# Attention B: where the causal mask of the row maxima is added

## The chip, the cores and the metric

One Trainium2 chip, one core of it. The metric is the device time of one execution of the whole program, in microseconds (us). The program is a small hybrid model of eight stages that run one after the other in one launch: attention A, gated MLP, attention B, gated MLP, a linear recurrence, a mixture of experts, a delta rule, and the mixture of experts again.

## The reference

Only attention B is touched. With S = 1024 tokens, 4 sequences, 16 heads of 8 channels, and one key and one value head shared by all query heads:

```python
latent = x @ Wc_down
q = (latent @ Wq_up).reshape(Bsz, Tlen, N_HEAD, HEAD_DIM)
kv = latent @ Wkv_up
k, v = (kv[..., :HEAD_DIM], kv[..., HEAD_DIM:])
scale = 1.0 / np.sqrt(HEAD_DIM)
att = jnp.einsum('bthd,bsd->bhts', q, k) * scale
att = jnp.where(causal[None, None], att, -jnp.inf)
att = jax.nn.softmax(att, axis=-1)
y = jnp.einsum('bhts,bsd->bthd', att, v).reshape(Bsz, Tlen, C)
return y @ Wc_proj
```

The softmax needs, for each query of each head, the maximum of its scores over the keys up to its own position. The kernel computes these maxima in a pass of their own ("row maxima") and takes them off the scores before the exponential.

## The kernel before, in words

The core of attention B is `attend_shared` (L1079 on). It makes 16 iterations, each for one sequence and a group of four heads (4 x 4 = 16). In iteration `it` four things run side by side, on queues whose order is written out by hand:

- Scores of iteration `it` (and the first block of the next), keys on the partitions: `make_scores` on TensorE, in nine blocks of 2 x 1024 columns, two halves each. The diagonal blocks get their mask by a product of the identity with the table `neg_kq` (L1183). This part is not changed.
- Their exponentials on ScalarE (L1301), and the sums of values on TensorE (`sum_values`, L1236), nine per iteration.
- Row maxima for iteration `it + 2`, queries on the partitions: `make_rows` on TensorE, `maxima` on VectorE. There are 36 units per iteration. The first eight, c = 0 to 7 (`c < TB`), are the near ones: the diagonal block of 128 queries by 128 keys of each of the four heads, side by side in 512 columns (L1199). A fifth product of 512 columns, identity times `neg_qk`, adds -1e30 where the key is later than the query (L1201). VectorE then takes four maxima in one reduction (L1336). The other 28 units are far: keys wholly before the queries, no mask, one or two products (L1208) and one or two reductions (L1343).
- The maxima of iteration `it + 1`: when all units are reduced, VectorE takes the maximum over the parts, M (L1348); TensorE turns M so that the queries lie along the free axis (`turn`, L1216); VectorE negates it (`neg`, L1353) and splits it into three bfloat16 parts (`split`, L1353 to L1360); SyncE writes them to memory and loads them back as three more rows of the queries (L1130 to L1133), so that the product of scores subtracts the maximum by itself.

Units go through `rows`, three slots of 512 columns in PSUM (NR = 3, unit c in slot c % 3). TensorE makes unit c only when VectorE has read unit c - 3 (`s_read`, L1196); VectorE reads it when TensorE has made it (`s_rows`, L1334). Slot 2 also takes the turned M: so units 0 and 1 stand ahead of the split, and TensorE may not make unit 2 before `neg` has been read out of that slot (`turned_is_read`, L1218, called at L1253). On VectorE the order of one iteration is: units 0 and 1, split, units 2 to 35, M.

On TensorE the calls of `make_rows` are dealt out by `some_rows` between the halves of the scores and the sums of values; the queue is in order, so a unit that has to wait for its slot holds up the scores and sums behind it. The row maxima run two iterations ahead: for iterations 0 and 1 they are made ahead of the loop with nothing beside them, the loop's 14 first iterations make those of 2 to 15, and the last two iterations make none.

The tables `ident`, `neg_kq` and `neg_qk` are loaded in float32 and turned to bfloat16 once, at the start of the program (L292).

Of the kernel before, what the change touches and what calls it, by code (L numbers as in the profile page):

```python
# [10 lines left out]
ALU = mybir.AluOpType  # L11
ACT = mybir.ActivationFunctionType
AX_X = mybir.AxisListType.X

P = 128
# [16 lines left out]
LOWEST = -3.0e38  # L32
# [188 lines left out]
def load_x(nc, x_in, consts, X, XnT, C, GWT, w_gate, w_up, w_down):  # L221

    scale = float(np.float32(1.0 / 127.0))
    tables = [n for n in consts if n in C]
    with Stage(nc, "load") as st:
# [6 lines left out]
        ident = st.sem("ident")  # L232
# [43 lines left out]
        @block.vector  # L276
        def _(dve):
            for g in range(NG):
                dve.wait_ge(s_x[g], 16)
                tail.stats(dve, g)  # L280
                tail.shift(dve, g)
                if g:
                    tail.invert(dve, g - 1)
                    tail.centre(dve, g - 1)
            tail.invert(dve, NG - 1)
            tail.centre(dve, NG - 1)
            dve.wait_ge(s_w, 48)
            for k in range(3):
                dve.tensor_scalar(wide[:, k, :, :], raw[:, k, :, :], scale, None, ALU.mult).then_inc(s_wide, 1)
            dve.wait_ge(ident, 16)  # L290
            dve.wait_ge(done, 16 * (len(tables) - 1))
            for name in ("ident", "neg_kq", "neg_qk"):  # L292
                dve.tensor_copy(C[f"{name}_b"][:, :], C[name][:, :]).then_inc(cast, 1)


# [762 lines left out]
NUNIT = TB + 4 * len(FAR_ROWS)  # L1058
# [20 lines left out]
def attend_shared(nc, name, V, OT, C, scale, load, nload, mx):  # L1079


    with Stage(nc, name) as st:
        Q = st.sb("Q", [QC + PARTS, 2, 4, S], BF16)
        K = st.sb("K", [QC + PARTS, 2, 1, S], BF16)
        Qm = st.sb("Qm", [QC, 2, 4, S], BF16)
        Km = st.sb("Km", [QC, 2, 1, S], BF16)
# [2 lines left out]
        Vs = st.sb("Vs", [P, 2, TB, 32])  # L1089
        top = st.sb("top", [P, 4, TB, 3])  # L1090
        M = st.sb("M", [P, 4 * TB])
        neg = st.sb("neg", [4 * TB, P])
        rest = st.sb("rest", [4 * TB, P])
        parts = st.sb("parts", [4 * TB, PARTS, P], BF16)
# [2 lines left out]
        NR = 3  # L1097
        rows = st.ps("rows", [P, NR, GW])
# [8 lines left out]
        s_ot = st.sem("ot")  # L1107
        s_rows = st.sem("rows")
        s_read = st.sem("read")
        s_top = st.sem("top")  # L1110
        s_turned = st.sem("turned")
        s_split = st.sem("split")
# [59 lines left out]
        def _(pe):  # L1172
            def four(table):
                return table[:, :].rearrange("p (a n) -> p a n", a=1).to_broadcast([P, 4, P])
# [19 lines left out]
            def make_rows(it, u, c):  # L1194

                pe.wait_ge(s_read, it * NUNIT + (c + 1))  # L1196
                if c < TB:
                    for j in range(4):
                        pe.matmul(rows[:, c % NR, j * P:(j + 1) * P], Qm[:, u, j, c * P:(c + 1) * P],  # L1199
                                  Km[:, u, 0, c * P:(c + 1) * P], start=(j == 0), stop=False, skip_group_check=True)  # L1200
                    mm = pe.matmul(rows[:, c % NR, :], C["ident_b"][:, :], four(C["neg_qk_b"]), start=False,  # L1201
                                   stop=True, skip_group_check=True)
                else:
                    j, unit = (c - TB) % 4, FAR_ROWS[(c - TB) // 4]
                    at = 0
                    for qb, kb, n in unit:
                        end = at + n * P
                        mm = pe.matmul(rows[:, c % NR, at:end], Qm[:, u, j, qb * P:(qb + 1) * P],  # L1208
                                       Km[:, u, 0, kb * P:(kb + n) * P], start=True, stop=True)
                        at = end  # L1210
                mm.then_inc(s_rows, 1)
# [117 lines left out]
        def _(dve):  # L1329
            def maxima(it, units):  # L1330
                if units[0] == 0:
                    dve.wait_ge(s_top, it + 1)
                for c in units:
                    dve.wait_ge(s_rows, it * NUNIT + (c + 1))  # L1334
                    if c < TB:
                        ins = dve.reduce_max(top[:, :, c, 0], rows[:, c % NR, :].rearrange("p (j n) -> p j n", j=4),  # L1336
                                             AX_X)
                    else:
                        j, unit = (c - TB) % 4, FAR_ROWS[(c - TB) // 4]
                        at = 0  # L1340
                        for qb, kb, n in unit:
                            end = at + n * P
                            ins = dve.reduce_max(top[:, j, qb, kb // 4 + 1:kb // 4 + 2], rows[:, c % NR, at:end], AX_X)  # L1343
                            at = end
                    ins.then_inc(s_read, 1)
                if units[-1] == NUNIT - 1:
                    dve.wait_ge(s_read, it * NUNIT + (NUNIT + NR))
                    dve.reduce_max(M[:, :], top[:, :, :, :].rearrange("p j k b -> p (j k) b"), AX_X).then_inc(s_top, 1)  # L1348

# [1180 lines left out]
def build(nc, I, consts, out):  # L2530
    with ExitStack() as ctx:
        X = ctx.enter_context(nc.sbuf_tensor("X", [P, NT, D], F32))
        C = {n: ctx.enter_context(nc.sbuf_tensor(f"c_{n}", list(a.shape), F32)) for n, a in consts.items()
             if n not in ("turn_c", "turn_s")}
        XnT = ctx.enter_context(nc.sbuf_tensor("XnT", [P, TOK], F32))
        for n in ("ident", "neg_kq", "neg_qk"):
            C[f"{n}_b"] = ctx.enter_context(nc.sbuf_tensor(f"c_{n}_b", [P, P], BF16))
        gate_ctx = ctx.enter_context(ExitStack())
        GWT = GateWeights(nc, gate_ctx)
# [46 lines left out]
```

## Time and profile before

| | us |
|---|---|
| median of 3 runs | 2183.29 |
| lowest to highest | 2182.9 to 2191.57 |
| profiled execution, its own time | 2182.73 |
| its span in the trace | 2180.9 |
| TensorE busy in the span | 1885.7 (86%) |
| VectorE busy | 1439.9 (66%) |
| ScalarE busy | 1039.3 (48%) |

The span is that of the instructions in the trace; the execution's own time has 1.8 us around it. The core stage of attention B lies between about 643 us (first row unit) and 1177 us (last sum of values). Busy time of TensorE counts matrix products, whose ends are modelled; weight loads are listed apart as PEld. Where two instructions of one engine overlap in the trace, the second starts before the end shown for the first, so that the distance of starts tells the pace and not the duration.

### The profile page before, as it was taken

The page shows a single profiled execution, that of the slowest core. Times are in us where ns is not written, and L with a number is a line of the kernel's source. Part 1 is how long each engine was busy: PE and PEld are TensorE (multiplying, and loading weights), DVE is VectorE, ACT ScalarE, POOL GpSimd, SP SyncE. Part 2 cuts the span into 40 slices and gives each one's busy share as a digit, 9 for nine tenths or more (in the row PEclk, how much of TensorE's full clock was granted, in tenths as well). Part 3 has the DMA queues.
Part 4 walks back from the last instruction along what each step waited for, and adds up shares of the span by engine and source line. Part 5 has one row for each costly group of instructions (what it writes and reads, how often), then busy time and mean ns, then how long its engine had stood idle before and what let it go on. Part 6 is the DMA issues. An engine that isn't in the chain of part 4 may idle for free. (4 is left out here: it accounts for less than half of the span.)

```text
span 2180.9 us, 42557 instructions
## 1 busy us (share of the span) xinstructions
PE 1885.7 (86%) x15254; PEld 1162.9 (53%) x15254; DVE 1439.9 (66%) x3231; ACT 1039.3 (48%) x1441; POOL 507.7 (23%) x458
## 2 busy tenths in 40 slices
PE   5489998988859999999998786799996899679998
PEld 3244434455523444444444554577663899567776
DVE  5267777764438888888872446688784664657787
ACT  2178888844331656565566435233334332423333
POOL 0100000000230000000000020366864425126666
PEclk9789999998875999999999898899997999879999
DMA  4400000000042133223310001000000000000000
GB/s 108 99 19 14 22 16 20 15 3 1 2 100 52 37 53 52 45 44 55 55 30 2 1 2 40 1 1 1 1 1 11 1 1 1 1 1 11 11 11 11
DMA packets 47801, 51.89 MB, mean 24 GB/s; under 512 B 12284, under 2 KB 30860, under 8 KB 47636
## 3 DMA queue, kind: packets, MB, share of 16 engines
q1 hardware_dynamic: 45872, 50.19, 11.7%
q8 instruction: 68, 1.11, 0.2%
q14 instruction: 49, 0.40, 0.1%
q10 hardware_dynamic: 1812, 0.18, 0.1%
HBM read 37.63 MB, written 12.71 MB: 23 GB/s over the span
## 5 line engine op out<-in xcount | busy, mean ns | idle before, releaser
L1862 POOL TENSOR_TENSOR X<-X,moe_part 128x512 f32<-128x512 f32 x256 | 324.8, 1269 | 208.7 <-DVE moe_part L1817 207.1
L1301 ACT ACTIVATE attn2s_Pr<-attn2s_scores 128x1024 f32<-128x1024 f32 x288 | 282.4, 1022 | 177.7 <-PE attn2s_scores L1189 120.1
L1343 DVE TENSOR_REDUCE attn2s_top<-attn2s_rows 128x1 f32<-128x512 f32 (+3 forms) x640 | 298.3, 526 | 54.4 <-PE attn2s_rows L1208 52.9
L1730 PEld LDWEIGHTS moe_y<-experts_w2T,moe_glu 128*128 128x128 f32 x2048 | 268.0, 192 | 121.5 <-issue 119.0
L733 ACT ACTIVATE attn0s_Pr<-attn0s_scores 128x1024 f32<-128x1024 f32 x288 | 279.2, 1022 | 65.6 <-PE attn0s_scores L667 65.5
L1787 ACT ACTIVATE moe_glu<-moe_limited 128x512 f32<-128x512 f32 x256 | 160.7, 629 | 265.7 <-DVE moe_limited L1808 265.7
L1721 PE MATMUL moe_h<-XnT,experts_w1T 128*128 128x512 f32 x512 | 266.9, 604 | 22.8 <-PEq L54 22.8
L1730 PE MATMUL moe_y<-experts_w2T,moe_glu 128*128 128x128 f32 x2048 | 269.3, 275 | 0.5 <-ACT moe_glu L1787 0.5
L1808 DVE TENSOR_SCALAR moe_limited<-moe_h,experts_b 128x512 f32<-128x512 f32 x256 | 192.1, 750 | 70.9 <-PE moe_h L1721 69.9
L667 PE MATMUL attn0s_scores<-attn0s_Q,attn0s_K 32*128 32x128 f32 (+3 forms) x2304 | 169.3, 409 | 58.3 <-ACT attn0s_Pr L733 24.1
L751 DVE TENSOR_SCALAR attn0s_Pr<-attn0s_Pr 128x1024 f32<-128x1024 f32 x224 | 155.5, 694 | 67.0 <-ACT attn0s_Pr L733 64.5
L1817 DVE TENSOR_TENSOR moe_part<-moe_y,routes 128x512 f32<-128x512 f32 x256 | 176.9, 691 | 34.2 <-PE moe_y L1730 1.7
L1208 PE MATMUL attn2s_rows<-attn2s_Km,attn2s_Qm 72*128 72x512 bf16 (+3 forms) x640 | 169.8, 334 | 3.8 <-DVE attn2s_top L1343 2.1
L667 PEld LDWEIGHTS attn0s_scores<-attn0s_Q,attn0s_K 32*128 32x128 f32 x2304 | 88.8, 190 | 150.1 <-ACT attn0s_Pr L733 116.4
L1236 PE MATMUL attn2s_summed<-attn2s_Pr,attn2s_Vs 128*32 128x128 f32 (+3 forms) x2304 | 166.2, 389 | 0.7 <-ACT attn2s_Pr L1301 0.7
L695 PE MATMUL attn0s_summed<-attn0s_Pr,attn0s_Vs 128*32 128x128 f32 (+3 forms) x2304 | 155.0, 388 | 1.0 <-DVE attn0s_Pr L751 1.0
L1189 PE MATMUL attn2s_scores<-attn2s_Q,attn2s_K 75*128 75x512 bf16 (+3 forms) x640 | 133.9, 317 | 1.6 <-ACT attn2s_Pr L1301 0.8
L1208 PEld LDWEIGHTS attn2s_rows<-attn2s_Km,attn2s_Qm 72*128 72x128 bf16 x640 | 53.8, 98 | 127.1 <-DVE attn2s_top L1343 83.6
L1169 POOL COPY attn2s_Vs<-attn_V 128x64 f32 x16 | 3.7, 236 | 497.6 <-PE attn2s_summed L1236 497.2
L1336 DVE TENSOR_REDUCE attn2s_top<-attn2s_rows 128x4 f32<-128x512 f32 x128 | 85.9, 690 | 45.8 <-PE attn2s_rows L1201 44.6
L749 DVE SCALAR_TENSOR_TENSOR attn0s_Pr<-attn0s_Pr,c_cap 128x1024 f32<-128x1024 f32 x64 | 75.5, 1222 | 39.4 <-ACT attn0s_Pr L733 39.4
L695 PEld LDWEIGHTS attn0s_summed<-attn0s_Pr,attn0s_Vs 128*32 128x32 f32 x2304 | 56.1, 110 | 76.9 <-DVE attn0s_Pr L751 42.9
(358 smaller groups left out, 2649.0 us busy)
## 6 DMA issues: line engine op xcount, KB each, us to landing
attn2s_Qm<-attn_qc SPq DMA_DIRECT2D x144, 64.0 KB
attn2s_Q<-attn_qc SPq DMA_DIRECT2D x144, 64.0 KB
attn0s_K<-attn_k SPq DMA_DIRECT2D x64, 48.0 KB
attn0s_Q<-attn_q SPq DMA_DIRECT2D x64, 48.0 KB
attn_qc<-attn2p_parts SPq DMA_DIRECT2D x8, 384.0 KB
attn2s_Km<-attn_kc SPq DMA_DIRECT2D x144, 16.0 KB
attn2s_K<-attn_kc SPq DMA_DIRECT2D x144, 16.0 KB
X<-in_L_attn_a_x_dram SPq DMA_DIRECT2D x8, 256.0 KB, 5.4
```

What stands on the lines that cost most here:

```text
L667: mm = pe.matmul(scores[:, half(n, j // 2), j % 2, at:at + w], K[rows, u, kb * P:(kb + 1) * P], Q[rows, u, q0:q0 + w], start=True, stop=True)
L695: mm = pe.matmul(summed[32 * j:32 * j + 32, q0 // GW, q0 % GW:q0 % GW + w], Vs[:, u, kb, j, :], Pr[:, n % NPR, j, at:at + w], start=(i in ...
L733: act.activation(Pr[:, n % NPR, 2 * h:2 * h + 2, :], scores[:, half(n, h), :, :], ACT.Exp, scale=scale).then_inc(s_exp, 1)
L1208: mm = pe.matmul(rows[:, c % NR, at:end], Qm[:, u, j, qb * P:(qb + 1) * P], Km[:, u, 0, kb * P:(kb + n) * P], start=True, stop=True)
L1236: mm = pe.matmul(summed[32 * j:32 * j + 32, q0 % GW:q0 % GW + w], Vs[:, u, kb, :], pr, start=(n == 0 and p in (0, LOW_SUMS)), stop=True, s ...
L1301: act.activation(Pr[:, (NB * u + i) % NPR, 2 * h:2 * h + 2, :], scores[:, h, :, :], ACT.Exp, scale=scale).then_inc(s_exp, 1)
L1343: ins = dve.reduce_max(top[:, j, qb, kb // 4 + 1:kb // 4 + 2], rows[:, c % NR, at:end], AX_X)
L1721: pe.matmul(h[:, n % 2, :], EX.w1T[:, e, :], XnT[:, g * GW:(g + 1) * GW], start=True, stop=True).then_inc(s_h, 1)
L1730: mm = pe.matmul(y[:, n % RING, i, :], glu[:, n % RING, i * P:(i + 1) * P], EX.w2T[:, e, :], start=True, stop=True)
L1808: dve.tensor_scalar(limited[:, n % RING, :], h[:, n % 2, :], EX.b1[:, n % E:n % E + 1], LIMIT, ALU.add, ALU.min).then_inc(s_lim, 1)
L1817: dve.tensor_tensor(part[:, n % RING, :, :], y[:, n % RING, :, :], r, ALU.mult).then_inc(s_part, 1)
L1862: pool.tensor_tensor(xt, xt, part[:, n % RING, :, :], ALU.add).then_inc(s_sum, 1)
```

## The change

The near units lose their mask product on TensorE; their four products are now four closed groups. VectorE reads each head's 128 columns in an operation of its own, which adds the float32 table `neg_qk`, writes the sum to a new buffer `masked`, and writes the maximum to `top`. As all near units write `masked`, VectorE waits for its own previous unit (`s_read` up to c + NR) ahead of each, and marks it with an increment of a new semaphore `s_near`. The bfloat16 copy of `neg_qk` goes.

```diff
-            for name in ("ident", "neg_kq", "neg_qk"):
+            for name in ("ident", "neg_kq"):
                 dve.tensor_copy(C[f"{name}_b"][:, :], C[name][:, :]).then_inc(cast, 1)
...
+        masked = st.sb("masked", [P, 4, P])
...
+        s_near = st.sem("near")
...
                     for j in range(4):
-                        pe.matmul(rows[:, c % NR, j * P:(j + 1) * P], Qm[:, u, j, c * P:(c + 1) * P],
-                                  Km[:, u, 0, c * P:(c + 1) * P], start=(j == 0), stop=False, skip_group_check=True)
-                    mm = pe.matmul(rows[:, c % NR, :], C["ident_b"][:, :], four(C["neg_qk_b"]), start=False,
-                                   stop=True, skip_group_check=True)
+                        mm = pe.matmul(rows[:, c % NR, j * P:(j + 1) * P], Qm[:, u, j, c * P:(c + 1) * P],
+                                       Km[:, u, 0, c * P:(c + 1) * P], start=True, stop=True)
...
                     dve.wait_ge(s_rows, it * NUNIT + (c + 1))
                     if c < TB:
-                        ins = dve.reduce_max(top[:, :, c, 0], rows[:, c % NR, :].rearrange("p (j n) -> p j n", j=4),
-                                             AX_X)
+                        dve.wait_ge(s_read, it * NUNIT + (c + NR))
+                        dve.sem_inc(s_near, 1)
+                        for j in range(4):
+                            ins = dve.tensor_tensor_reduce(out=masked[:, j, :], in0=rows[:, c % NR, j * P:(j + 1) * P],
+                                                           in1=C["neg_qk"][:, :], scale=1.0, scalar=LOWEST, op0=ALU.add,
+                                                           op1=ALU.max, accum_out=top[:, j, c, 0:1])
```

## Rows read from the trace of the kernel before

**Rows 1.** The page: busy time by engine, and the group of near reductions.
```profile
PE 1885.7 (86%) x15254; PEld 1162.9 (53%) x15254; DVE 1439.9 (66%) x3231; ACT 1039.3 (48%) x1441; POOL 507.7 (23%) x458
...
L1336 DVE TENSOR_REDUCE attn2s_top<-attn2s_rows 128x4 f32<-128x512 f32 x128 | 85.9, 690 | 45.8 <-PE attn2s_rows L1201 44.6
```

**Rows 2.** Busy time by windows: attention A's core, a pass ahead of B's loop, B's loop.
```profile
core 0: us, PE busy (x) PEld busy (x) DVE busy (x) ACT busy (x) POOL busy (x), PEclk, DMA share, GB/s
250.00:300.00 50.00, 45.01 (x677) 20.70 (x680) 36.94 (x48) 42.00 (x43) 1.74 (x2) 1.00 0.06 16
680.00:692.00 12.00, 11.51 (x31) 2.33 (x32) 12.00 (x29) 0.00 (x0) 0.00 (x0) 0.50 0.13 25
800.00:900.00 100.00, 97.09 (x901) 44.62 (x902) 81.66 (x172) 59.79 (x65) 0.71 (x3) 1.00 0.34 51
```

**Rows 3.** Timeline of VectorE, one iteration: start, us, engine, line, operation, count, idle before.
```profile
762.05 0.25 DVE L1348 TENSOR_REDUCE attn2s_M<-attn2s_top 128x32 f32<-128x96 f32 x1
762.70 1.29 DVE L1336 TENSOR_REDUCE attn2s_top<-attn2s_rows 128x4 f32<-128x512 f32 x2 [0.40 <-PE attn2s_rows L1201]
763.91 0.27 DVE L1353 TENSOR_SCALAR attn2s_neg<-attn2s_rows 32x128 f32<-32x128 f32 x1
...
765.48 1.29 DVE L1336 TENSOR_REDUCE attn2s_top<-attn2s_rows 128x4 f32<-128x512 f32 x2
...
793.48 0.25 DVE L1348 TENSOR_REDUCE attn2s_M<-attn2s_top 128x32 f32<-128x96 f32 x1
```

**Rows 4.** Timeline of TensorE, the near part of the same iteration.
```profile
762.38 0.27 PE L1216 MATMUL attn2s_rows<-c_ident,attn2s_M 128*32 128x128 f32 x1
...
764.31 0.39 PE L1199 MATMUL attn2s_rows<-attn2s_Km,attn2s_Qm 72*128 72x128 bf16 x4 [1.08 <-DVE attn2s_neg L1353]
...
766.54 0.38 PE L1201 MATMUL attn2s_rows<-c_neg_qk_b,c_ident_b 128*128 128x512 bf16 x1
766.76 0.60 PE L1189 MATMUL attn2s_scores<-attn2s_Q,attn2s_K 75*128 75x256 bf16 x4
767.20 0.39 PE L1199 MATMUL attn2s_rows<-attn2s_Km,attn2s_Qm 72*128 72x128 bf16 x4
...
768.52 0.40 PE L1199 MATMUL attn2s_rows<-attn2s_Km,attn2s_Qm 72*128 72x128 bf16 x4
...
769.42 0.40 PE L1199 MATMUL attn2s_rows<-attn2s_Km,attn2s_Qm 72*128 72x128 bf16 x4
...
770.75 0.38 PE L1208 MATMUL attn2s_rows<-attn2s_Km,attn2s_Qm 72*128 72x512 bf16 x1
...
772.73 0.61 PE L1208 MATMUL attn2s_rows<-attn2s_Km,attn2s_Qm 72*128 72x512 bf16 x2
...
773.61 0.38 PE L1208 MATMUL attn2s_rows<-attn2s_Km,attn2s_Qm 72*128 72x512 bf16 x1
```

**Rows 5.** Timeline of VectorE in the two passes ahead of the loop.
```profile
644.39 1.47 DVE L1336 TENSOR_REDUCE attn2s_top<-attn2s_rows 128x4 f32<-128x512 f32 x2 [18.46 <-PE attn2s_rows L1201]
...
650.08 17.60 DVE L1343 TENSOR_REDUCE attn2s_top<-attn2s_rows 128x1 f32<-128x512 f32 x40
...
670.11 1.37 DVE L1336 TENSOR_REDUCE attn2s_top<-attn2s_rows 128x4 f32<-128x512 f32 x2
...
676.20 16.08 DVE L1343 TENSOR_REDUCE attn2s_top<-attn2s_rows 128x1 f32<-128x512 f32 x35
```

**Rows 6.** VectorE, small operations: reductions of 128 columns by form, then timelines elsewhere.
```profile
L1343 DVE TENSOR_REDUCE attn2s_top<-attn2s_rows 128x1 f32<-128x128 f32 x128 | 36.2, 282 | 0.0
...
1363.28 0.29 DVE L1644 TENSOR_TENSOR route_gates<-route_logits,experts_gb 128x128 f32<-128x128 f32 x1 [3.12 <-PE route_logits L1628]
1363.49 0.62 DVE L1648 MAX8 route_best<-route_gates 128x8 f32<-128x16 f32 x7
...
1372.69 0.08 DVE L1659 MATCH_VALUE_LOAD route_rest_g<-route_best,route_gates 128x8 f32 x1
1372.76 0.17 DVE L1659 MATCH_REPLACE8 route_rest_g<-route_best,route_gates 128x24 f32<-128x24 f32 x1
```

More of the change, by code:

```diff
@@ L2535, in build @@
         XnT = ctx.enter_context(nc.sbuf_tensor("XnT", [P, TOK], F32))
-        for n in ("ident", "neg_kq", "neg_qk"):
+        for n in ("ident", "neg_kq"):
             C[f"{n}_b"] = ctx.enter_context(nc.sbuf_tensor(f"c_{n}_b", [P, P], BF16))
```

## The prediction

> **What bounds the kernel now.** I read the page first: TensorE is the busiest engine over the whole span [rows 1], but that is an average over eight stages, and the change touches one. So the second view is the busy time by windows. In the heart of Attention B's core stage (800 to 900 us) TensorE is busy 97% of the time at the full granted clock, VectorE 82%, ScalarE 60% [rows 2]. TensorE is the bound there, with VectorE close behind; an edit that takes from the first and gives to the second has 18 us in 100 to spend, if the work were spread evenly. It is not: all the edited units stand together, eight in a row at the head of each iteration. Hence the third view, the timelines of VectorE and TensorE over one iteration [rows 3, 4].
>
> An iteration is found by the final maximum M (L1348): it starts at 762.05 and again at 793.48 [rows 3], 31.4 us apart. VectorE then reads units 0 and 1 (from 762.70), makes `neg` at 763.91, finishes the split and reads unit 2 from 765.48 [rows 3]. TensorE turns M at 762.38, does one block of value sums, and then waits: the first product of unit 2 starts at 764.31 after 1.08 us idle, 0.13 us behind the end of `neg` (763.91 + 0.27) [rows 3, 4]. So from M to unit 2 VectorE already sets the end; behind it TensorE does (no other idle time in its rows [rows 4]). The stage's first 50 us are different again: two passes of row maxima run with nothing beside them, and VectorE goes through 40 far reductions with no idle time at all [rows 5].
>
> **The change part by part.** Times are counted from unit 2's first product (764.31), called t0; unit k is the k-th row unit, its slot in PSUM that of unit k-3.
>
> Removed on TensorE: 128 mask products, eight per iteration. One holds TensorE for 0.22 us (766.54 to 766.76) [rows 4]. Those of units 0 and 1 come off in front of the turn of M, which waits for VectorE's M (762.05 + 0.25, turn at 762.38) [rows 3, 4]: worth nothing. The six of units 2 to 7 are worth up to 6 x 0.22 = 1.32 us per iteration.
>
> Removed on VectorE: one reduction of 512 columns per near unit, 0.69 us with 0.61 to 0.65 us from start to start (the two from 762.70 take 1.29 together) [rows 1, 3].
>
> Added on VectorE: four fused operations of 128 columns per near unit (512 in all), and a wait for the previous unit's last operation with a semaphore increment behind it. No row shows this operation. Three numbers describe it: p from one start to the next, d the length of the last, g the gap before the next unit's first.
> - Dear end: a fused operation no cheaper than an addition of 128 columns and a maximum of 128 columns done apart. The addition takes 0.29 us and lets the next start after 0.21 (1363.28 to 1363.49), the maximum takes 0.28 and, with the same 0.07 to 0.08 us of overlap, 0.21 [rows 6]: p 0.42, d 0.49.
> - Cheap end: the addition alone, p 0.21, d 0.29 [rows 6].
> - Between them: the addition and a small second instruction that writes the maximum out. The small companions that come in pairs in this trace (value load and replace) follow each other after 0.07 us [rows 6]: p 0.21 + 0.08 = 0.29, d 0.36. I take this, since an accumulated value has to leave the engine in some way and the addition's row is the nearest in size and operands.
> - g: from the end of `neg` to the product that waits for it pass 0.13 us, and from the end of M (762.30) to unit 0 (762.70), with two waits and the loop's branch between, 0.40 [rows 3, 4]. A wait on the engine's own operation with no branch is nearer to the first: I take 0.12, between 0.04 and 0.2.
>
> The Trainium skill ("VectorE: DVE Perf Modes", section "Two Vector instructions with no wait between them") says that an operation which also writes out its accumulator is two instructions, the second an accumulator read; by that the price is the middle one, without it the cheap one. The same page ("Rules for kernel authors") speaks against this edit: fusing does not pay, the count of operations is what to keep low; here it rises from one to four per unit.
>
> One unit takes E = 3p + d = 1.23 us, and T = E + g = 1.35 us from unit to unit, against 0.65. What follows from it, per iteration:
> 1. M to t0. Two units take 2E + g - 0.08 (`neg` overlaps the unit before it, 762.70 + 1.29 against 763.91 [rows 3]) = 2.50 us instead of 1.21: t0 comes 1.29 us later, all of it added to TensorE's idle 1.08 us.
> 2. Behind t0. VectorE starts unit 2 at 1.17 (765.48) and ends it at 2.40, then one unit per 1.35: 3.75, 5.10, 6.45, 7.80, and unit 7 at 9.15; the first far unit (unchanged, 0.62) at 9.77. TensorE may start unit k 0.13 us behind the end of unit k-3. Unstalled it would start unit 5 at 767.20 - 764.31 - 3 x 0.22 = 2.23, unit 6 at 3.33, unit 7 at 4.01, unit 8 at 5.12, 10 at 7.10 and 11 (the second of the pair from 772.73) at 7.32 [rows 4]. Each of them finds its slot taken; the last, unit 11, starts at 9.77 + 0.13 = 9.90 instead of today's 8.64: +1.26. Unit 12 follows 0.66 later in today's order (773.61), by when unit 9 has been read: from there TensorE leads again, and the far part, bound by it today, keeps its length.
> 3. Together +2.55 us per iteration. In a formula, 8T - 2g - 8.0: the near part has become a row of VectorE's operations, and TensorE's 1.32 us only lengthen its waits. 14 iterations make row maxima: +36 us.
>
> The two passes ahead of the loop are wholly VectorE's: eight near units take 5.69 us (644.39 to 650.08) and 6.09 (670.11 to 676.20) [rows 5]; at T = 1.35 each takes 10.7. That is +5.0 and +4.6, less 0.4 for the first mask product, which stands ahead of everything at the half clock: +9 us. The last two iterations make no rows. One conversion of 128 columns of the mask table goes at the start, nothing. SyncE's transfer of the split maxima stands in its queue behind the loads of the next queries and keys (L1127 to L1131), and TensorE needs it only at the end of the iteration: a split that is later by 1.3 us delays nobody.
>
> Sum: 36 + 9 = +45 us on the profiled execution's own 2182.7 (span 2180.9): 2228 us. The median of the runs, 2183.3, is half a microsecond from it.
>
> **Bounds.** Every 0.1 us in T is 16 x 0.8 = 12.8 us. Dear end: E = 1.75, T = 1.87: 14 x 6.7 + 18 = +112, 2295 us. Cheap end: E = 0.92, T = 1.04: 14 x 0.1 + 4 = +5, 2188; with g 0.04 as well, T = 0.96, some -3, 2180.
>
> **Rivals.**
> - The four do not overlap: each fused operation starts only when the one before has ended, so p = d = 0.36, T = 1.56. Then 14 x 4.2 + 12.5 = +72 us, 2255. For it: nothing is known of how an operation with an accumulator gives way to the next. Against it: additions, reductions and maxima all start the next one 0.07 us or more ahead of their ends [rows 3, 6]. The Trainium skill ("VectorE: DVE Perf Modes", section "The DRAIN you can't avoid") says that the next operation does not start until the pipe is empty; these rows contradict it, and the forecast goes by the rows.
> - Dearer still, as two full passes: the dear end, 2295.
> - The fused operation is as cheap as a plain addition: 2188, no change that can be told. For it: the row of the addition. Against it: the maximum would have to come out free.
> - Faster: TensorE stays the bound behind t0 and all of the 1.32 us per iteration come off. It needs a unit whose reads take no longer than today's 0.69 us: then step 1 adds 0.2, step 2 takes 1.32, 14 x -1.1 = -15 us, 2167. It decides from T = 1.00 downward, and to show beyond the noise T must be below 0.91, thus p below 0.17, under every row of 128 columns here. That is against it.
> - The clock: TensorE waits in the near part for some 5 us of 13. Where VectorE set the pace ahead of the loop the granted clock was 0.50 (680 to 692), while a stage in which TensorE is 90% busy kept 1.00 (250 to 300) [rows 2]. If the near part fell to the half clock, unit 11's 7.32 us of TensorE work would double to 14.6 against 9.9: +4.7 more per iteration, 2294 us. Against it: every wait in the near part is below 1 us but the one ahead of t0, which grows to some 2.4.
>
> **How the numbers follow.** From no change, 0.5% (11 us) is what a measurement of this kernel can tell. Forecast, T between 1.2 and 1.5, 2209 to 2247: 0.45. No overlap or a price between it and the dear end: 0.22. Two full passes or more: 0.10. The clock: 0.06. Cheap, 2180 to 2209: 0.13, of which 0.08 lie within 0.5%. Faster: 0.04. So faster 0.04, same 0.08, slower 0.88. The range runs from the cheap end to the dear one, 2190 to 2296, and leaves out some 0.2.
>
> **What would show it.** Right: 512 fused operations with starts about 0.29 us apart; starts of M 34.0 us apart instead of 31.4; idle time of TensorE ahead of L1199 and L1208, ended by VectorE's maxima; `neg` about 2.5 us behind unit 0's start; the first far reduction ahead of the loop some 5 us later; everything behind the stage shifted and unchanged. Wrong: near units without any wait of TensorE in units 5 to 11 (the faster case), a granted clock below 1.00 in the loop (the clock case), or a far part that takes longer than its 21 us.

## The result, and the profile after

The changed kernel takes 2323 us (median of 4 runs, 2312 to 2328) against 2183: a ratio of 1.063, with a 95% interval of 1.061 to 1.065. Slower, as forecast, but by 140 us where 45 were forecast, and outside the range (2190 to 2296). Ratios leave out runs more than 1.5% above the fastest of their kernel: one (2243) of the first experiment below and three of the third, which is given none.

The page of the changed kernel, first its span and busy times (the fused operations stand in L1339), then the instruction transfers:

```profile
span 2326.0 us, 43324 instructions
...
PE 1981.7 (85%) x15126; PEld 1190.1 (51%) x15126; DVE 1478.1 (64%) x4126; ACT 1044.3 (45%) x1441; POOL 508.6 (22%) x458
...
q14 instruction: 81, 0.66, 0.1%
...
L1339 DVE CUSTOM_DVE_ANT_0 attn2s_masked<-attn2s_rows,c_neg_qk 128x128 f32<-128x128 f32 x512 | 119.6, 287 | 85.4 <-PE attn2s_rows L1201 43.0
```

Against [rows 1], TensorE has 128 products fewer and is yet busy 96 us longer: its products have become slower. The instruction queue q14 moved 81 packets, 49 in the kernel before. Where the time went is seen by the final maxima M, in the view by tile (count, shortest, median and longest in ns, first and last start), before and after:

```profile
L1348 DVE TENSOR_REDUCE attn2s_M<-attn2s_top x16: 253/253/253, 667.7 to 1137.4; 128x32 f32<-128x96 f32 x16
```

```profile
L1352 DVE TENSOR_REDUCE attn2s_M<-attn2s_top x16: 252/253/253, 670.5 to 1277.5; 128x32 f32<-128x96 f32 x16
```

From first to last M it is 469.7 us before and 607.0 after: 137.3 of the 140 us lie in the 15 intervals between, and 2.7 ahead of the first M. The mean interval in the loop is 40.3 us ((1277.5 - 753.7) / 13), where 31.3 was before and 34.0 forecast. The busy times by windows, to be laid beside [rows 2]:

```profile
core 0: us, PE busy (x) PEld busy (x) DVE busy (x) ACT busy (x) POOL busy (x), PEclk, DMA share, GB/s
...
800.00:900.00 100.00, 91.97 (x674) 39.20 (x673) 67.29 (x265) 46.21 (x49) 0.47 (x2) 0.74 0.20 37
1000.00:1100.00 100.00, 91.91 (x649) 39.07 (x647) 65.31 (x269) 44.84 (x47) 0.47 (x2) 0.71 0.20 41
```

In the loop the granted clock is 0.74 on the mean of the first window, after 1.00 before, and VectorE is busy 67 us in 100 instead of 82. It isn't VectorE that fills the time. The loss begins with the first iteration, from the second M to the third: 37.1 us before (693.8 to 730.9), 54.3 after (699.5 to 753.7). The half clock at which the passes ahead of the loop run lasts into it, and in the changed kernel much longer (busy time by windows, before and after):

```profile
700.00:748.00 48.00, 47.18 (x464) 22.12 (x462) 39.05 (x79) 27.51 (x30) 0.24 (x1) 0.98 0.31 53
```

```profile
700.00:748.00 48.00, 46.94 (x250) 17.86 (x249) 24.26 (x98) 20.09 (x20) 0.00 (x0) 0.50 0.17 31
```

The timeline of VectorE in one iteration (compare [rows 3]):

```profile
789.57 0.25 DVE L1352 TENSOR_REDUCE attn2s_M<-attn2s_top 128x32 f32<-128x96 f32 x1
794.12 0.29 DVE L1339 CUSTOM_DVE_ANT_0 attn2s_masked<-attn2s_rows,c_neg_qk 128x128 f32<-128x128 f32 x1 [4.30 <-issue]
...
803.47 0.29 DVE L1339 CUSTOM_DVE_ANT_0 attn2s_masked<-attn2s_rows,c_neg_qk 128x128 f32<-128x128 f32 x1 [1.05 <-PE attn2s_rows L1201]
803.68 0.08 DVE L1339 DVE_READ_ACCUMULATOR2_ANT attn2s_top<- 128x1 f32 x1
803.68 0.29 DVE L1339 CUSTOM_DVE_ANT_0 attn2s_masked<-attn2s_rows,c_neg_qk 128x128 f32<-128x128 f32 x1
...
804.59 0.29 DVE L1339 CUSTOM_DVE_ANT_0 attn2s_masked<-attn2s_rows,c_neg_qk 128x128 f32<-128x128 f32 x1 [0.19 <-DVE attn2s_top L1339]
...
830.39 0.25 DVE L1352 TENSOR_REDUCE attn2s_M<-attn2s_top 128x32 f32<-128x96 f32 x1
```

Three things are to be seen. M ends at 789.82 and unit 0 starts at 794.12: VectorE stands for 4.30 us and waits for nothing the profile shows ("issue"). The fused operations start 0.21 us apart (803.47, 803.68); the accumulator read, 0.08 us, starts together with the next of them and costs no time of its own. And the next unit's first starts at 804.59, 1.12 us behind this unit's. TensorE in the same iteration (compare [rows 4]):

```profile
789.24 0.39 PE L1201 MATMUL attn2s_rows<-attn2s_Km,attn2s_Qm 72*128 72x128 bf16 x4
789.88 0.28 PE L1216 MATMUL attn2s_rows<-c_ident,attn2s_M 128*32 128x128 f32 x1 [0.26 <-DVE attn2s_M L1352]
...
796.50 0.60 PE L1201 MATMUL attn2s_rows<-attn2s_Km,attn2s_Qm 72*128 72x128 bf16 x4 [5.76 <-DVE attn2s_neg L1357]
...
798.04 0.61 PE L1201 MATMUL attn2s_rows<-attn2s_Km,attn2s_Qm 72*128 72x128 bf16 x4
...
805.82 0.63 PE L1208 MATMUL attn2s_rows<-attn2s_Km,attn2s_Qm 72*128 72x512 bf16 x1
...
833.64 0.61 PE L1201 MATMUL attn2s_rows<-attn2s_Km,attn2s_Qm 72*128 72x128 bf16 x4 [2.09 <-DVE attn2s_neg L1357]
```

Its wait ahead of unit 2 is 5.76 us here and 2.09 in the next iteration, against 1.08 before. Behind it a group of four small products takes 0.61 us instead of 0.39, and the next 512-column group 0.63 instead of 0.38: TensorE is at the half clock. By windows of this same iteration:

```profile
789.00:796.00 7.00, 1.48 (x25) 0.85 (x23) 2.48 (x18) 1.72 (x2) 0.00 (x0) 0.76 0.41 79
796.00:804.00 8.00, 7.50 (x63) 4.39 (x64) 5.92 (x45) 2.05 (x2) 0.00 (x0) 0.50 0.49 86
804.00:812.00 8.00, 8.00 (x49) 3.03 (x47) 4.66 (x18) 3.92 (x5) 0.00 (x0) 0.64 0.15 38
812.00:831.00 19.00, 18.75 (x158) 7.82 (x155) 15.72 (x36) 12.45 (x14) 0.24 (x1) 1.00 0.02 4
```

The clock is 0.50 through the near part, and comes back only in the far part. Over the 13 later iterations of the loop it falls in each, 2.4 to 4.8 us behind M, and stays at half for 10 to 34 us.

### The profile page after: what moved, and what is told of

It is laid out like the page before. It is cut to its first block and busy times, and to the rows that moved or that the text cites. A ratio compares the mean times of both kernels' runs of the same rounds, so it can differ in the third digit from the quotient of the medians.

```text
span 2326.0 us, 43324 instructions
## 1 busy us (share of the span) xinstructions
PE 1981.7 (85%) x15126; PEld 1190.1 (51%) x15126; DVE 1478.1 (64%) x4126; ACT 1044.3 (45%) x1441; POOL 508.6 (22%) x458
## 5 line engine op out<-in xcount | busy, mean ns | idle before, releaser
L1236 PE MATMUL attn2s_summed<-attn2s_Pr,attn2s_Vs 128*32 128x128 f32 (+3 forms) x2304 | 202.7, 461 | 0.7 <-ACT attn2s_Pr L1301 0.7
L1208 PE MATMUL attn2s_rows<-attn2s_Km,attn2s_Qm 72*128 72x512 bf16 (+3 forms) x640 | 194.2, 373 | 4.0 <-DVE attn2s_top L1339 3.0
L1339 DVE CUSTOM_DVE_ANT_0 attn2s_masked<-attn2s_rows,c_neg_qk 128x128 f32<-128x128 f32 x512 | 119.6, 287 | 85.4 <-PE attn2s_rows L1201 43.0
L1191 PE MATMUL attn2s_scores<-attn2s_Q,attn2s_K 75*128 75x512 bf16 (+3 forms) x640 | 159.0, 365 | 1.6 <-ACT attn2s_Pr L1301 0.8
L1201 PE MATMUL attn2s_rows<-attn2s_Km,attn2s_Qm 72*128 72x128 bf16 x512 | 71.4, 289 | 77.8 <-DVE attn2s_neg L1357 48.2
L1208 PEld LDWEIGHTS attn2s_rows<-attn2s_Km,attn2s_Qm 72*128 72x128 bf16 x640 | 57.7, 104 | 151.3 <-DVE attn2s_top L1347 100.1
L1201 PEld LDWEIGHTS attn2s_rows<-attn2s_Km,attn2s_Qm 72*128 72x128 bf16 x512 | 46.9, 128 | 115.7 <-DVE attn2s_top L1339 77.7
```

The costliest lines, as they stand in the source:

```text
L1236: mm = pe.matmul(summed[32 * j:32 * j + 32, q0 % GW:q0 % GW + w], Vs[:, u, kb, :], pr, start=(n == 0 and p in (0, LOW_SUMS)), stop=True, s ...
```

## The experiments

The first experiments ask for TensorE's and VectorE's part by themselves. The table gives medians; the ratio is that to the kernel before, and the clock is the mean granted clock of the profiled run (changed kernel: 0.76). The edits are shown as short diffs against the kernel named.

| run | us (lowest to highest) | ratio, 95% interval | clock, 740 to 1100 us |
|---|---|---|---|
| TensorE's edit alone | 2230 (2203 to 2243) | 1.017 (1.010 to 1.024) | 0.86 |
| changed, short loop | 2301 (2297 to 2312) | 1.053 (1.051 to 1.055) | 0.76 |
| the same, no wait for the own unit | 2327 (2177 to 2341) | none given | 0.71 |
| before, late `neg` | 2229 (2226 to 2232) | 1.021 (1.018 to 1.024) | 0.94 |
| fused in place, TensorE's work kept | 2235 (2231 to 2237) | 1.024 (1.022 to 1.025) | 0.91 |
| fused in place, wait filled | 2192 (2189 to 2199) | 1.005 (1.002 to 1.007) | 1.00 |
| units 0 and 1 old, rest in place | 2179 (2173 to 2196) | 0.999 (0.996 to 1.001) | 1.00 |
| TensorE's edit alone, wait filled | 2164 (2162 to 2168) | 0.991 (0.990 to 0.993) | 1.00 |
| changed, short loop, wait filled | 2201 (2199 to 2204) | 1.008 (1.007 to 1.010) | 1.00 |
| before, longer loop body | 2188 (2183 to 2191) | 1.002 (1.001 to 1.003) | 1.00 |
| before, wait filled | 2186 (2181 to 2189) | 1.001 (1.000 to 1.002) | 1.00 |
| units 0 and 1 old, buffers, wait filled | 2168 (2166 to 2172) | 0.993 (0.992 to 0.995) | 1.00 |
| before, far longer loop body | 2249 (2245 to 2254) | 1.030 (1.028 to 1.033) | 0.94 |
| changed, loop body moved | 2325 (2318 to 2335) | 1.065 (1.061 to 1.069) | 0.74 |

**TensorE's edit alone.** Against the kernel before (the four products also become closed groups, as in the changed kernel):

```diff
-                    mm = pe.matmul(rows[:, c % NR, :], C["ident_b"][:, :], four(C["neg_qk_b"]), start=False,
-                                   stop=True, skip_group_check=True)
...
-                act.copy(OT[:, bass.ds(it, 1), cols].squeeze(1), summed[:, :]).then_inc(s_ot, 1)
+                act.activation(OT[:, bass.ds(it, 1), cols].squeeze(1), summed[:, :], ACT.Copy, bias=1.0).then_inc(s_ot, 1)
```

> The kernel before without the mask product on TensorE (the near maxima are then taken over unmasked scores; 1.0 is added to the sums when they are kept, so that no division by zero arises; both leave the output different from the reference). VectorE does what it did before. Theory A (the loss of the change comes from VectorE's side: its longer near units, the granted clock that falls behind the longer wait ahead of unit 2, and a stop at the head of each loop pass): nothing of this is here, so TensorE's six products per iteration come off where it is the bound: 14 x 1.32 = -18 us, about 2165, clock 1.00 in the loop, wait ahead of unit 2 still 1.1 to 1.5 us. Theory C (the clock falls because the near part has fewer matrix columns): the clock falls here too, and the time is 2230 or more.

The time is Theory C's, its account only in part: the clock falls, but not in every iteration. In the profiled run, eight of the loop's 13 intervals between two M are 29.8 to 30.1 us, 1.3 below the kernel before: the six products come off as the sum had it. But in five iterations the clock falls, and their intervals are 35 to 49 us. In one of these iterations the wait ahead of unit 2 is 0.82 us, no longer than before (view: TensorE's timeline, then busy time by windows):

```profile
862.10 0.39 PE L1199 MATMUL attn2s_rows<-attn2s_Km,attn2s_Qm 72*128 72x128 bf16 x4
862.75 0.28 PE L1214 MATMUL attn2s_rows<-c_ident,attn2s_M 128*32 128x128 f32 x1 [0.25 <-DVE attn2s_M L1346]
...
864.43 0.39 PE L1199 MATMUL attn2s_rows<-attn2s_Km,attn2s_Qm 72*128 72x128 bf16 x4 [0.82 <-DVE attn2s_neg L1351]
...
865.77 0.61 PE L1199 MATMUL attn2s_rows<-attn2s_Km,attn2s_Qm 72*128 72x128 bf16 x4
```

```profile
850.00:862.00 12.00, 12.00 (x86) 4.98 (x86) 10.15 (x27) 8.20 (x10) 0.24 (x1) 1.00 0.01 2
864.00:872.00 8.00, 7.57 (x65) 4.57 (x66) 4.87 (x12) 2.05 (x2) 0.00 (x0) 0.55 0.51 87
872.00:896.00 24.00, 24.00 (x115) 7.57 (x113) 10.80 (x16) 8.78 (x9) 0.00 (x0) 0.51 0.18 28
896.00:906.00 10.00, 10.00 (x73) 4.41 (x72) 8.67 (x25) 6.86 (x8) 0.24 (x1) 1.00 0.00 0
```

From 872 to 896 TensorE is busy throughout by the records, and the clock stays low all the same. So the theory that the length of the wait alone decides is refuted: without the mask products the clock falls in some iterations at the old wait of 0.8 to 1.1 us, at which it never falls in the loop of the kernel before, in its trace. Why in these five and not in the others is not shown.

**A short loop body.** Against the changed kernel:

```diff
-            with dve.Fori(0, LAST) as r:
-                iteration(r, 0)
-                iteration(r, 1)
+            with dve.Fori(0, 2 * LAST) as it:
+                iteration(it)
```

> The changed kernel with VectorE's loop written for one iteration per pass instead of two (14 passes of about 160 instructions instead of 7 of about 320); nothing else differs. Theory A: the 4.3 us that VectorE stands at the head of each second iteration go (7 x 4.3 = 30 us), since they are the fetch of instructions behind a loop body that has become too long; the clock still falls behind the wait of 2.1 us ahead of unit 2 in each iteration: 2280 to 2300. Theory B (the clock falls only because of these stops): 2200, clock 1.00. Theory D (the stop has nothing to do with the body's length): 2320 or more, with a stop in each pass.

2301, nearly within the expectation of Theory A: the stops are gone (M at 786.74, unit 0 at 787.56), and the time is 22 us lower.

**The same without the wait for the own unit.** Also against the changed kernel, with the short loop beside it:

```diff
-        masked = st.sb("masked", [P, 4, P])
+        masked = st.sb("masked", [P, NR, 4, P], BF16)
...
-                        dve.wait_ge(s_read, it * NUNIT + (c + NR))
...
-    out=masked[:, j, :]
+    out=masked[:, c % NR, j, :]
```

> As the short loop, and the near units write to three buffers (bfloat16, never read) by slot, so that VectorE need not wait for its own previous unit: its operations then follow each other at 0.215 us through the whole near part, T = 0.86 instead of 1.14. Units 0 and 1 take 1.7 us instead of 1.2 in the kernel before, so the wait ahead of unit 2 is about 1.6 us (1.1 before, 2.1 in the changed kernel). Theory A: if the clock bears 1.6 us, TensorE keeps its own pace behind unit 2 and the time is 2183 + 14 x (0.5 - 1.32) + 3 = 2175; if it does not, about 2260. Theory C: 2260 too. A value near 2175 says that the change can pay once the clock is kept.

One run met the first value: 2177, with a mean clock of 0.93 over the whole program. Three lay at 2327 to 2341, with 0.86: not the 2260 expected, and more than the short loop with its longer wait. In the profiled one of these the wait ahead of unit 2 is 1.7 us, and the clock stays at half for 10 to 31 us in each iteration. The schedule by itself is worth the forecast 2175; whether it is had depends on the clock.

**A late `neg`.** Against the kernel before:

```diff
                 dve.wait_ge(s_turned, it + 1)
+                for _ in range(6):
+                    dve.reduce_max(idle[:, _:_ + 1], C["neg_kq"][:, :], AX_X)
                 dve.tensor_scalar(neg[:, :], rows[0:4 * TB, NR - 1, 0:P], -1.0, None, ALU.mult).then_inc(s_split, 1)
```

> The kernel before, mask product and single reductions as they were, with six small VectorE reductions of a constant (their results unused) put ahead of neg, so that it ends about 1.3 us later and TensorE waits some 2.3 us ahead of unit 2 instead of 1.1. Theory A (that wait is what makes the granted clock fall): the clock is 0.5 for some 14 us of each iteration, and the time rises by 14 x (1.3 + about 6.5) = 110 us to about 2290. Without such an effect of the wait: 14 x 1.3 = +18, 2201, clock 1.00. The second would put the clock's fall down to what the change does in units 2 to 7.

In between. The wait grew to 2.0 to 2.2 us and the clock did fall in ten of the 14 iterations, but it was back within 3 to 10 us, where the changed kernel needs 10 to 34. Windows of one iteration each, first this run, then the changed kernel with the short loop, whose wait is 2.0 us (one of the four iterations of 13 in which its clock stays down for 31 us; in the other nine it is 14):

```profile
736.00:742.00 6.00, 6.00 (x44) 3.60 (x47) 3.04 (x7) 2.05 (x2) 0.00 (x0) 0.50 0.55 74
742.00:748.00 6.00, 6.00 (x50) 2.33 (x43) 3.57 (x6) 2.52 (x3) 0.00 (x0) 0.93 0.58 83
748.00:756.00 8.00, 8.00 (x85) 3.33 (x86) 6.96 (x12) 5.05 (x6) 0.00 (x0) 1.00 0.21 30
```

```profile
824.00:832.00 8.00, 5.71 (x63) 3.90 (x65) 6.31 (x47) 2.85 (x4) 0.00 (x0) 0.72 0.48 87
832.00:840.00 8.00, 8.00 (x42) 2.52 (x34) 4.18 (x26) 2.41 (x3) 0.00 (x0) 0.50 0.56 84
840.00:848.00 8.00, 8.00 (x54) 3.54 (x51) 4.06 (x6) 2.99 (x4) 0.00 (x0) 0.50 0.11 17
848.00:856.00 8.00, 8.00 (x40) 2.15 (x41) 3.59 (x6) 3.27 (x4) 0.00 (x0) 0.50 0.00 0
856.00:869.00 13.00, 13.00 (x89) 5.13 (x82) 10.01 (x27) 7.57 (x9) 0.24 (x1) 0.91 0.00 0
```

At the same length of wait, the near part with the mask products brings the clock back in it, the one without them does so only in the far part. It takes both: the wait lets the clock fall, and the thin near part behind it keeps it down. TensorE's edit alone says the same of the second half: VectorE's work and the waits are the old ones there, and the clock, once fallen, stays down for 10 to 41 us.

**Fused operations in place, TensorE's work kept; the same with the products left out and the wait filled.** Both write the fused result back into the unit's own slot (`out=rows[...]`), with the short loop. The first adds ahead of the four products

```diff
+                    pe.matmul(rows[:, c % NR, :], C["ident_b"][:, :], four(C["neg_qk_b"]), start=True, stop=True)
```

and the second ahead of `turned_is_read`, in front of unit 2

```diff
+                            for _ in range(7):
+                                pe.matmul(summed[:, :], zero[:, :], four(C["neg_kq_b"]), start=False, stop=True,
+                                          skip_group_check=True)
                             turned_is_read(it + 1)
```

> Short loop, the fused operations write back into their own slot in PSUM (no buffer, no wait for the own previous unit), and TensorE keeps all its mask products: it writes the table into the slot first, where the four products then overwrite it, so that it is pure extra work of the old size at the old place. TensorE's near part has the columns of the kernel before; the wait ahead of unit 2 is about 1.6 us instead of 1.1. Theory A2 (the clock falls when the wait ahead of unit 2 and the columns missing in the near part come together, and with fewer columns it also comes back late): the clock stays at 1.00 or falls for 3 to 7 us as in the run with the late neg; 2183 + 14 x 0.5 + 3 = 2193 if it stays, up to 2225. Theory A (the wait alone decides): the clock falls in most iterations for 14 us and more, 2280 or more. If writing into PSUM is slow, the fused operations stand more than 0.22 us apart.

> Short loop and fused operations in place as in the run beside it, no mask products on TensorE (as in the changed kernel), and seven products of zeros, 512 columns each (1.5 us), added to the sums of values just ahead of unit 2, so that TensorE works through the wait. Units 2 to 7 still lack their mask products. If the idle time of that wait is what lets the clock fall: clock 1.00, 2183 + 14 x (0.5 - 1.3) + 3 = 2175. If it is the columns that units 2 to 7 have lost: the clock falls as in the short loop without waits, 2260 to 2340.

The first is 2235, 10 above the highest value of Theory A2 and far below Theory A's 2280: with the old columns and a wait of 1.9 us (in place the fused operations stand 0.25 us apart, not 0.21, so that the wait is longer than expected) it behaves as the late `neg` did, with the clock back within 3 to 10 us. The second is 2192, clock 1.00 in every iteration. The missing columns do no harm once TensorE has something to do in the wait. The time is 17 us above the 2175 expected for a kept clock, as every interval is 31.6 us; the slower operations in place are the likely reason.

**Units 0 and 1 old.** Mask product and single reduction for c < 2, fused in place for the rest, short loop.

> Units 0 and 1 as in the kernel before (mask product on TensorE, one reduction), units 2 to 7 fused, in place, short loop. The wait ahead of unit 2 is back at 1.1 us, and six mask products (1.3 us of TensorE's time) are gone. Clock at 1.00: 2183 - 18 + 2 = 2167. Theory A (the wait alone decides, and 1.1 us is borne as in the kernel before): 2167. Theory A2 (wait and missing columns together): the clock falls in some iterations as in the run without mask products and with VectorE untouched, 2180 to 2240 and wide apart from run to run.

2179, ten runs from 2173 to 2196, between the two expectations. The wait is 1.0 us again; in the profiled run (2176) the clock never falls in the loop and the interval is 30.7, and the two slowest runs have the lowest mean clocks (0.925 and 0.922, the fastest 0.934). The profiled run's distance to 2167 is likely the in-place operations' 0.25 us; no run shows that by itself.

**TensorE's edit alone, wait filled** (five products of zeros):

> As the first experiment (mask product left out on TensorE, VectorE as before, 1.0 added to the sums; output different from the reference), with five products of zeros of 512 columns (1.1 us) in the wait ahead of unit 2. There the undisturbed iterations took 29.9 us instead of 31.3, but the clock fell in five of 14. If the idle time of the wait is the reason: clock 1.00 throughout and 2183 - 18 = 2165 in every run. If the missing columns are: as the first, 2200 to 2245.

2164, all runs within 6 us. Together with the first experiment: the same kernel without these products of no use takes 66 us more and scatters by 40. In the first iteration of the loop the half clock left from the passes ahead ends at 704 us with them and at 732 without.

**The changed near part, short loop, wait filled** (eight products):

> The changed kernel's near part as it is (fused operations, buffer, wait for the own previous unit), with the short loop and eight products of zeros (1.8 us) in the wait ahead of unit 2. Beside the short loop alone (2301) this gives the share of the clock. If the idle time of the wait lets the clock fall: clock 1.00, iterations near 31.3 + 0.7, together 2183 + 14 x 0.7 + 6 + 2 for the extra loop branches = 2200, thus a share of 100 us. If the slower row of units 2 to 7 lets it fall by itself: 2250 or more.

2201, as expected by the first theory. Busy time by windows and TensorE's timeline:

```profile
800.00:900.00 100.00, 96.17 (x886) 43.94 (x883) 85.02 (x343) 58.75 (x63) 0.95 (x4) 1.00 0.28 47
```

```profile
770.05 0.28 PE L1219 MATMUL attn2s_rows<-c_ident,attn2s_M 128*32 128x128 f32 x1 [0.26 <-DVE attn2s_M L1359]
770.26 0.64 PE L1239 MATMUL attn2s_summed<-attn2s_Pr,attn2s_Vs 128*32 128x128 f32 x16
770.84 1.90 PE L1257 MATMUL attn2s_summed<-c_neg_kq_b,attn2s_zero 128*128 128x512 bf16 x8
772.93 0.39 PE L1204 MATMUL attn2s_rows<-attn2s_Km,attn2s_Qm 72*128 72x128 bf16 x4 [0.20 <-DVE attn2s_neg L1364]
```

This gives an account of the 140 us, as differences of neighbouring kernels: 17 for VectorE's longer near units (2201 - 2184), 100 for the clock (2301 - 2201), 22 from the short loop to the changed kernel (2323 - 2301). The first two are shown by the filled wait. The last is the price of the long loop in this kernel and not of a stop as such, as the moved loop body will show.

**Longer loop bodies in the kernel before.** Increments of an unused semaphore ahead of each far reduction, two (with a wait long met) in the first run, six in the second:

```diff
+                        for _ in range(6):
+                            dve.sem_inc(s_pad, 1)
```

> The kernel before with two increments of an unused semaphore and a wait that is long met ahead of each far reduction (56 far units in a loop pass), so that VectorE's loop body grows from about 200 to over 250 instructions while its work stays the same; the additions lie in the far part, where VectorE has idle time. Theory A (a long body makes VectorE stop at the loop's head for 4 us while instructions are fetched): a stop of some 4 us in each second iteration, transfers of the instruction queue in the loop, and, as TensorE then waits 4 us ahead of unit 2, the clock falls there: 2183 + 7 x 4.3 + 7 x 4 = 2240. Theory D (the stop belongs to the fused operations): 2183 to 2190.

> The kernel before with six increments of an unused semaphore ahead of each far reduction: VectorE's loop body grows from 202 instructions (a pass of two iterations, by the trace) to about 540, far over the 330 of the changed kernel, with no fused operation in it. Theory A (a stop at the loop's head comes when the body is long, by length or by where it lies among the blocks in which instructions are fetched): stops of some 4 us in each pass, transfers of the instruction queue in the loop, and the clock falls behind them: 2240 or more. Theory D (only the fused operations bring it): no stop, 2185 to 2200.

The first grew the pass from 202 to 314 instructions and no stop came (q14: 51 packets), as by Theory D. The second has 538 instructions a pass and no fused operation, and stops at the head of six of its seven passes like the changed kernel (q14: 90 packets), against Theory D:

```profile
767.78 0.25 DVE L1351 TENSOR_REDUCE attn2s_M<-attn2s_top 128x32 f32<-128x96 f32 x1
772.31 1.29 DVE L1337 TENSOR_REDUCE attn2s_top<-attn2s_rows 128x4 f32<-128x512 f32 x2 [4.28 <-issue]
```

So the fused operations as such don't bring the stop. Of the 66 us that this kernel loses, some 19 are the increments' own: an iteration without a stop takes 32.5 us instead of 31.2, and there are 14. And with the mask products in place the clock comes back within 7 to 10 us even behind waits of 4.2 to 5.1 us.

**The loop body moved.** The changed kernel with 100 increments ahead of VectorE's loop, its 330 instructions a pass unchanged:

> The changed kernel with 100 increments of an unused semaphore on VectorE just ahead of its loop, so that the loop body (330 instructions) lies 100 instructions further on; some 5 us are added once. Theory A1 (the stop depends on where the body lies among the blocks of the instruction fetch; the body of 314 instructions in the kernel before did not stop): the stops go or stay according to position; if they go, the time is that of the short loop, about 2300 + 5. Theory A3 (it depends on length alone, with a limit between 314 and 330): the stops stay, 2325 to 2330. Theory D (the fused operations): the stops stay too.

The stops are gone, and the queue shows 52 packets: at this length it is the place of the body that decides. The Trainium skill ("Runtime: NRT & Kernel Launch", section "Instruction fetch mechanics") describes this: instructions arrive in blocks, and a taken branch whose target isn't in the blocks at hand waits for its transfer. By that rule, the runs agree: 202 and 314 instructions without a stop, 538 with, 330 with or without by position. The time didn't fall, though: 2325, where some 2305 were expected. The increments hold VectorE up once, for 10.0 us, but the iteration in which they do is no longer than in the changed kernel (52.4 us against 54.3). In the profiled run the clock stays low for some 30 us in six of the 13 later iterations, where the short loop has four; why is not shown. So the 22 us can be had back with the stops or not, by what the clock does.

**Control and a better version.**

> The kernel before with five products of zeros (1.1 us) in the wait ahead of unit 2 and nothing else. The wait there is 1.1 us, so the products fit in it nearly whole: 2183 to 2188, no change that can be told. A clear gain would mean that the kernel before loses to the clock too, which its rows don't show (1.00 in the loop).

No gain and hardly a loss, 1.001: the filling costs nothing where it fits into the wait, and has nothing to mend there. The last is the kernel that the others point to: units 0 and 1 old, units 2 to 7 fused into three bfloat16 buffers by slot with no wait for the own unit, short loop, five products of zeros in the wait, and the split's remainder kept in `neg` to save its buffer.

> A version meant to beat both: units 0 and 1 as in the kernel before, units 2 to 7 fused into three buffers by slot (0.215 us apart, no wait for the own previous unit), short loop, the split's rest made in place to find the room, and five products of zeros in the wait ahead of unit 2. TensorE's six mask products come off and the clock is held: 14 x -1.3 + 2 (loop branches) + 2 (passes ahead of the loop) = -14, 2169, iterations of 30.1 us, the same in every run. If the products of zeros don't hold the clock for want of the six mask products, it spreads to 2200 in some runs; if TensorE is held up by VectorE in units 5 to 11, iterations of 30.7 us as with the operations in place, 2176.

2168, 0.7% below the kernel before: small, but clear of 1 by its interval. VectorE's timeline shows fused operations and the first far reductions without a gap, and by windows TensorE is busy the whole time:

```profile
801.02 0.29 DVE L1351 CUSTOM_DVE_ANT_0 attn2s_masked<-attn2s_rows,c_neg_qk 128x128 bf16<-128x128 f32 x1
801.24 0.09 DVE L1351 DVE_READ_ACCUMULATOR2_ANT attn2s_top<- 128x1 f32 x1
801.24 0.29 DVE L1351 CUSTOM_DVE_ANT_0 attn2s_masked<-attn2s_rows,c_neg_qk 128x128 bf16<-128x128 f32 x1
801.45 0.08 DVE L1351 DVE_READ_ACCUMULATOR2_ANT attn2s_top<- 128x1 f32 x1
801.45 4.34 DVE L1359 TENSOR_REDUCE attn2s_top<-attn2s_rows 128x1 f32<-128x512 f32 x7
```

```profile
800.00:900.00 100.00, 100.00 (x936) 45.52 (x935) 88.58 (x319) 62.58 (x67) 0.71 (x3) 1.00 0.37 55
```

## Why the prediction was wrong

**What bounds the kernel** held as long as the clock did: TensorE in the far part, VectorE from M to unit 2. The intervals at clock 1.00 come out near it: 31.3 - 1.3 = 30.0 us without mask products in units 2 to 7 (29.9 to 30.1 measured, 30.1 in the best version).

**The price of the fused operation** was taken too high: p 0.29 and d 0.36 us, measured 0.21 and 0.29, the cheap end. The second instruction is there, 0.08 us as taken from the pairs in [rows 6], but it runs beside the next fused operation. The gap g was taken at 0.12 and is 0.19: T = 1.12 instead of 1.35. With these, the formula gives 14 x (8 x 1.12 - 0.38 - 8.0) + (16 x 1.12 - 0.4 - 12.2) = 8 + 5 = 13 us; with the wait filled and the short loop 17 were measured. So the term forecast at +45 us was really some +15 (13 by the formula, 17 measured), and the step by which the unit row turns into time (VectorE sets the pace, TensorE's gain is lost in waits) is right. The rival without overlap fell with it: the operations start 0.21 us apart at a duration of 0.29. The sentence that the prediction takes from the Trainium skill ("VectorE: DVE Perf Modes", section "The DRAIN you can't avoid") is not contradicted by its rows, as it wrote: the same section adds that a next operation which is not held starts earlier.

**The clock** is the step that failed. The sum put it at nothing, and said that the far part keeps its length; it stood among the rivals with 2294 us and a chance of 0.06. Measured, it is 100 us, and the far part, 22.7 us from its first product (770.75) to M (793.48) [rows 3, 4], takes 23.9 to 32.8 in the changed kernel (24.6 in the iteration shown above). The argument against it was that the waits in the near part are below 1 us but for the one of 2.4; that one wait (2.1 us measured) is enough with the thinner near part behind it, and the first experiment shows that without the mask products 0.8 to 1.1 us can be. The comparison with attention A's core, 90% busy at clock 1.00 [rows 2], said nothing on this: it is an average, and the fall hangs on one place in an iteration. The rival's price was near (112 us in all, where 117 were measured without the stops), but by luck: it took too much for VectorE (45, not 17) and too little for the clock (66, not 100), as it had the half clock end with the near part.

**The stops at the loop's head** had no place in the prediction at all, though the change more than doubled the instructions of the near units; the short loop, without them, is 22 us faster. The prediction counted VectorE's instructions by their time alone.

**The rest** came as said: the turn of M still waits for M, so two of eight mask products are worth nothing (VectorE's M releases it after 0.26 us idle); the wait ahead of unit 2 grew to 2.1 us (forecast 2.4) where no stop stands in front; M's split and its transfers delay nobody (from 740 to 1277 us TensorE's only waits of note are for `neg` and M). Of the signs that were to show it wrong, two appeared: a granted clock below 1.00 in the loop, and a far part that takes longer than before.

## What to carry to other kernels

Before giving a vector engine the work of TensorE, look at the longest wait of TensorE in an iteration and not at its busy share: if the edit lengthens that wait or thins the products around it, a clock at 1.00 can't be counted on, and a few products of zeros in the wait are a cheap insurance and a sharp test. Count the instructions of a loop body too, and look at the instruction queue and the idle time marked "issue" at the loop's head. A kernel whose runs lie 40 to 160 us apart while its work is the same is telling of the clock.

## What the runs showed of the hardware that was not expected

- An operation with an accumulator output is two instructions in the trace (0.29 and 0.08 us), but a row of them of 128 columns keeps a pace of 0.21 us; written back into PSUM instead of SBUF the pace is 0.25 us and the mean of one 327 ns instead of 287.
- The granted clock, once fallen, stayed at the half level for 24 us (872 to 896) with TensorE busy throughout by the records; with the mask products in the near part it was back within 3 to 10 us in the three kernels where it fell. What in TensorE's work brings it back was not isolated.
- Products of zeros in the wait held the granted clock at 1.00 through the loop in the profiled runs of four kernels that lack all or six of the eight mask products (five to eight products of 512 columns).
- One stop at a loop's head for instructions is 3.9 to 4.3 us with a body of 330 instructions, and 3.5 to 4.4 with one of 538.
